# One tile's senders in every other step of the second edge block: from an on-chip table by one-hot products instead of a gather

## The chip, the cores and the metric

The kernel runs on one core of a Trainium2 chip. Its time is the device time of one execution in microseconds (us), less is better. The time before is the median of three runs, 14309.52 us (14305.86 to 14312.04). The profile is of one more execution, 14309.83 us, whose span from the first to the last instruction is 14307.7 us.

## The reference

A graph of 12,500 nodes and 412,500 edges, sorted by receiver. First a graph convolution (two layers, sums over edges of 16-wide rows), then an interaction network: encoders for nodes and edges, two edge blocks each followed by a node block, and a decoder. The change touches the second edge block:

```
def _mlp(x, w0, b0, w1, b1):
    return jax.nn.silu(x @ w0 + b0) @ w1 + b1
...
for s in range(S):                       # S = 2, D = H = 64
    ce = jnp.concatenate([e, n[senders], n[receivers]], axis=-1)
    e = e + _ln(_mlp(ce, edge_blk_w0[s], ...), ...)
    agg = jax.ops.segment_sum(e.astype(jnp.float32), receivers, num_segments=num_nodes)
    cn = jnp.concatenate([n, agg.astype(n.dtype)], axis=-1)
    n = n + _ln(_mlp(cn, node_blk_w0[s], ...), ...)
```

`ce @ w0` is taken apart: each node phase computes `n @ w0[64:128]` once a node into the DRAM table `ta_d` (12,544 rows of 64 floats), and `n @ w0[128:192]` into `tb_d`. An edge then needs the row of `ta_d` of its sender, which may be any node, and the row of `tb_d` of its receiver.

## The kernel before

Edges go through in tiles of 128 (one per partition), 8 tiles a step, 403 steps. The stages run one after the other: tables and weights; the convolution loop twice (`conv_loop`) with a node stage between; the node encoder; the first edge block (`block_loop("s0", 0, ...)`), a node phase, the second edge block (`block_loop("s1", 1, ...)`, about 10,030 to 14,100 us), and the last node phase with the decoder (`node_phase("n1", ...)`).

Inside an edge block each engine has its own program. `drive` (L662) calls each engine's `step(j, i, b)` for the first 19 steps unrolled, then in a loop on the engine itself, 8 steps a turn (b = 3 to 10), then for the tail. The order is written out by hand: in step j an engine works on several tiles' groups at different ages, `j - offset`, and waits on semaphores counted by `done` and `landed`. For the second block the offsets are: gathers 2 (`L_GA`), windows 2 (`L_BW`), the expansion `Pt` 3, PRE 4 (`L_PRE`), LN 6 (`L_LN`), SEG 8 (`L_SEG`), the store 9.

- POOL (L1004): 8 indirect DMAs a step (L1012), one a tile; each fetches 128 rows of `ta_d` by the 8 columns of `ix` into one of 8 buffers `gt`. It waits for `ix` (copied by DVE three steps ahead) and for the buffer's last reader.
- PE, in the order of its step: LN of group j-6 (L1157, L1159: the second layer); PRE of group j-4 (L1189: the gathered rows are turned into PSUM; L1195: the receivers' windows by the one-hots `Pt`; L1201: the edges' own part), which waits for the gathers of that group; SEG of group j-8 (L1211: sums over receivers by the one-hots `P`).
- DVE: the copy of `ix` (L1054), `Pt` (L1043), the one-hots `P` of group j-6 (L707; it waits for SEG of group j-8, which reads the same one of two buffers), then the layer norm: L1070, the Newton steps (L157 to L168), L1034.
- ACT: squares, the hidden layer's SiLU, the copy of the sums out of PSUM; its queue loads half of the windows, `s_z`, and stores the sums. SP's queue loads the other half and the one-hots' rows `dl`.

The convolution loop already takes 3 of its 8 tiles from a table in SBUF by one-hot products: the table in three bf16 parts whose sum is the float, 63 products of 128x128 by 128x224 a step (L903), one-hots by L813, and a selection among 14 candidates (L801, L807).

```
done(eng, p_seg, j, L_LN + 2)
onehot(eng, P[(b - L_LN) % 2], columns, j - L_LN).then_inc(v_p.sem, 1)
```

Of the kernel before, what the change touches and what calls it, by code (L numbers as in the profile page):

```python
# [7 lines left out]
ALU = mybir.AluOpType  # L8
# [4 lines left out]
C = 98  # L13
NP = 128 * C
G = 8
NIT = 404
# [9 lines left out]
GL, GN = 14, 7  # L26
ROUND = 12582912.0


# [31 lines left out]
def build(nc, a, out):  # L61
    ctx = ExitStack()
    with ctx:
# [10 lines left out]
        dl_d = dram("dl_d", (NTP * 128,), BF16)  # L74
        hp_d = dram("hp_d", (NIT, XP * 128), F16)
        gi_d = dram("gi_d", (NP,), I32)
        ti_d = dram("ti_d", (NP,), I32)
# [96 lines left out]

        room = NA[:, :, :, :].rearrange("p h c f -> p (h c f)")
        tab = room[:, 0:NB * TABW].rearrange("p (q e) -> p q e", e=TABW)
# [221 lines left out]
        def weights():  # L398

            with ExitStack() as c:  # L400
# [12 lines left out]
                srch = srch.bitcast(I32)  # L413
                hpb = room[:, behind + 2 * NIT * XP:behind + 2 * NIT * XP + NIT * XP // 2].bitcast(F16)
                d_sh, v_hp, v_dl = mark("d_sh"), mark("v_hp"), mark("v_dl")
                w1t = [sbuf(c, f"w1t{i}", [128, 64]) for i in range(6)]
# [34 lines left out]
                def sp(eng):  # L451
# [30 lines left out]
                    eng.dma_start(hp_d.rearrange("j e -> (j e)").rearrange("(p n) -> p n", p=128), hpb[:, :]).then_inc(d_out.sem, 16)  # L482
                    eng.wait_ge(*v_xs(1))
                    eng.dma_start(xs_d.rearrange("(p c) f -> p (c f)", p=128),
                                  xs[:, :, :].rearrange("p c f -> p (c f)")).then_inc(d_out.sem, 16)
                    eng.wait_ge(*d_out(16 * (6 + 3 * len(SPLITS))))
                    eng.wait_ge(*d_w(16 * N_SP))
# [94 lines left out]

                def row_of(eng, to, node):

                    eng.tensor_scalar(to[:, :], node, 1.0 / GL, -(GL - 1) / (2.0 * GL), ALU.mult, ALU.add)
# [27 lines left out]
                def dve(eng):  # L613
# [4 lines left out]
                    for s in range(2):  # L618
# [5 lines left out]
                    eng.wait_ge(*d_sh(32))  # L624
                    row_of(eng, rown, srch[:, :])
                    eng.tensor_copy(hpb[:, :], rown[:, :]).then_inc(v_hp.sem, 1)
                    eng.drain()
                    row_of(eng, rown, colT[:, :].bitcast(I32))
                    eng.scalar_tensor_tensor(out=colT[:, :], in0=rown[:, :], scalar=-float(GL), in1=colT[:, :].bitcast(I32),
                                             op0=ALU.mult, op1=ALU.add)  # L630
                    for n in range(C // DC):
# [62 lines left out]
        def halves(eng, m, j, off, n):  # L694

            v = (j - off) * 2 + n
            if not isinstance(v, int) or v > 0:
                eng.wait_ge(m.sem, v + m.base)

        def settle(eng, sem):  # L700

            eng.sem_inc(sem, 1)
# [3 lines left out]
        def onehot(eng, P, columns, j):  # L706
# [11 lines left out]
        v_r, v_rest, a_part = [mark(f"e_{n}") for n in ("vr", "vrest", "apart")]  # L718
        p_u, v_red, v_tab = [mark(f"e_{n}") for n in ("pu", "vred", "vtab")]
        p_pe, a_he, p_xe, a_sqe, v_lne, p_zt, a_zt = [  # L720
            mark(f"e_{n}") for n in ("ppe", "ahe", "pxe", "asqe", "vlne", "pzt", "azt")]
# [15 lines left out]
        def conv_loop(tag, table, blank=False):  # L737
# [6 lines left out]
            with ExitStack() as c:  # L744
# [187 lines left out]
        def block_loop(tag, blk, seg_d):  # L932
# [14 lines left out]
            with ExitStack() as c:  # L947
# [23 lines left out]
                else:  # L971
                    sq, R = many("sq", [128, G, 64]), [r[:, :, :] for r in many("R", [128, G, 64])]
                wide = 2 * G if enc else G

                def windows(eng, which, j, b, first):
# [10 lines left out]

                def sp(eng):
                    def step(j, i, b):
                        if stage(j, L_DL) and (b - L_DL) % 2 == 0:
                            h = ((b - L_DL) // 2) % 2  # L990
                            done(eng, v_pt, j, L_DL + 3)
                            settle(eng, s_m[0])
                            eng.dma_start(dl[h][:, :], dl_d[bass.ds((j - L_DL) * (G * 128), 2 * G * 128)].partition_broadcast(128)
                                          ).then_inc(s_dl[h].sem, 16)
                        if stage(j, 0) and enc:
                            done(eng, p_pe, j, 2)
                            settle(eng, s_m[0])
                            eng.dma_start(at[b % 2][:, :], a["attr_t"][bass.ds(j, 1), :, :].rearrange("o p n -> p (o n)")
                                          ).then_inc(s_at[b % 2].sem, 16)
                        if stage(j, L_BW):  # L1000
                            windows(eng, mybir.EngineType.SP, j, b, 0)
                    drive(eng, step, L_BW)

                def pool(eng):  # L1004
                    def step(j, i, b):
                        if stage(j, L_GA):
# [11 lines left out]
                def dve(eng):  # L1018
# [8 lines left out]
                    else:  # L1027
                        for k in range(C):
                            eng.scalar_tensor_tensor(out=AG[:, k, :], in0=e_be[2][:, :], scalar=cnt[:, k:k + 1],
                                                     in1=AG[:, k, :], op0=ALU.mult, op1=ALU.add)  # L1030

                    def scaled(out, x, y):
# [18 lines left out]
                    def step(j, i, b):  # L1051
                        if stage(j, 0):
                            landed(eng, s_g, G, i, b, 5)
                            eng.tensor_copy(ix[(b + 3) % 8][:, :], srcT[:, bass.ds((j + 3) * G, G)]).then_inc(v_ix.sem, 1)  # L1054
# [8 lines left out]
                        if not enc and stage(j, L_LN):  # L1063
                            sums_onehot(j, b)
                        if enc and stage(j, E_V):
                            done(eng, a_sqe, j, E_V)
                            eng.reduce_sum(ss[:, G:2 * G], sqe, axis=AX.X)
# [85 lines left out]
                def pe(eng):  # L1153
# [8 lines left out]
                    def turned(out, rows):  # L1162
# [4 lines left out]
                        return last  # L1167

                    def step(j, i, b):
                        if stage(j, L_LN):  # L1170
# [12 lines left out]
                        if stage(j, L_PRE):  # L1183
                            k = (b - L_PRE) % 2
                            done(eng, a_h, j, PRE_X)
                            landed(eng, s_g, G, i, b, L_PRE)
                            rows = gt[(b - L_PRE) % 8][:, :, :].rearrange("p s f -> p (s f)")
# [11 lines left out]
                            else:  # L1199
                                landed(eng, s_z, 1, i, b, L_PRE)  # L1200
                            eng.matmul(pre[k][:, :], zw[blk][:, :], zt[(b - L_PRE) % DZ][:, :],  # L1201
                                       start=False, stop=True, skip_group_check=True).then_inc(p_pre.sem, 1)
                        if stage(j, L_SEG):
                            k = (b - L_SEG) % 2
# [26 lines left out]
                for k in range(8):  # L1231
                    s_g[k].passed(16 * G * turns(k, 8))
                for k in range(0 if enc else DZ):
# [296 lines left out]
        def node_phase(tag, seg_d, w0, b0, stage_i, edges=None, nxt=None):  # L1530

            with ExitStack() as c:
# [133 lines left out]
                def act(eng):  # L1666
                    warm(eng)

                    def go(s, n):
# [44 lines left out]
                def dve(eng):  # L1714
# [48 lines left out]
                    def go(s, n):  # L1763
# [133 lines left out]
```

## Time and profile before

| | before |
|---|---|
| median of 3 runs | 14309.52 us |
| the profiled execution | 14309.83 us |
| its span | 14307.7 us |
| PE busy | 12182.7 us, 85% |
| DVE busy | 10182.6 us, 71% |
| POOL busy | 10595.2 us, 74% |
| ACT busy | 3401.4 us, 24% |
| moved by DMA | 1647.85 MB, mean 115 GB/s |

Busy shares are averages over stages with different limits. Busy time of PE is modelled for pipelined matmuls, so the starts of one group and the next say more than the durations. The granted clock is given as a share of 2.4 GHz; 0.5 is the lower level of 1.2 GHz.

### The profile page before, as it was taken

To read this page: it belongs to the slowest core of one execution; us is meant where nothing else is said; L and a number is where in the kernel's file an instruction comes from. 1 tells how busy PE (TensorE), PEld (TensorE's weight loads), DVE (VectorE), ACT (ScalarE), POOL (GpSimd) and SP (SyncE) were. 2 spreads that over 40 slices of the span, in tenths; PEclk is the share of its full clock that TensorE was granted. 3 is DMA by queue.
4 is the path that set the end of the run, shared out by engine and by line. 5 is a ranking of instruction groups with operands and counts; after the bars stand their busy time and mean duration, and the time that the engine had idled before them with its cause. 6 is when DMAs were issued, how large, how long until landed. Compare 5 with 4: busy or idle time off the path is not lost. (4 is left out here: it accounts for less than half of the span.)

```text
span 14307.7 us, 359707 instructions
## 1 busy us (share of the span) xinstructions
PE 12182.7 (85%) x110864; PEld 10334.1 (72%) x110864; DVE 10182.6 (71%) x29519; ACT 3401.4 (24%) x6407; POOL 10595.2 (74%) x11087
## 2 busy tenths in 40 slices
PE   4999999779999996899999999996677777777776
PEld 4999999779999995666666666664555555555554
DVE  7999999769999997677777777777555555555555
ACT  0111111111111111333333333333111111111112
POOL 6777777777777776677777777776777777777775
PEclk7999999889999997899999999998777777777776
DMA  4222222232222222566666666664555555555552
GB/s 120 54 53 53 53 53 53 47 76 54 54 54 53 53 53 51 152 174 174 172 174 173 173 174 174 173 173 130 141 144 144 144 145 146 144 145 144 145 145 70
DMA packets 1874926, 1647.85 MB, mean 115 GB/s; under 512 B 1263469, under 2 KB 1493585, under 8 KB 1873889
## 3 DMA queue, kind: packets, MB, share of 16 engines
q10 hardware_dynamic: 865330, 862.03, 18.4%
q1 hardware_dynamic: 653328, 505.75, 12.6%
q0 software_dynamic: 355872, 276.24, 12.2%
q14 instruction: 324, 2.65, 0.1%
q8 instruction: 72, 1.18, 0.0%
HBM read 1031.86 MB, written 622.30 MB: 116 GB/s over the span
## 5 line engine op out<-in xcount | busy, mean ns | idle before, releaser
L1012 POOL DMA_INDIRECT s_gt<-ta_d,s_ix x6448 | 6111.1, 948 | 2077.7 <-issue 1947.0
L903 PE MATMUL pair<-g_part,g_Oh 128*128 128x224 bf16 x50778 | 5004.4, 259 | 149.0 <-DVE g_Oh L813 144.6
L903 PEld LDWEIGHTS pair<-g_part,g_Oh 128*128 128x128 bf16 x50778 | 4811.1, 98 | 167.3 <-issue 139.3
L784 POOL DMA_INDIRECT g_gt<-xs_d,g_ix x2015 | 1941.6, 964 | 632.4 <-issue 609.2
L784 POOL DMA_INDIRECT g_gt<-ys_d,g_ix x2015 | 1941.6, 964 | 627.3 <-issue 604.4
L1189 PE MATMUL pair<-ident,s_gt 128*128 128x128 f32 x3224 | 622.7, 326 | 1063.6 <-DMA s_gt<-ta_d,s_ix 1062.9
L813 DVE TENSOR_SCALAR g_Oh<-g_dl,iog 128x384 bf16<-128x384 f16 x5642 | 1523.3, 328 | 0.0
L707 DVE TENSOR_TENSOR s_P<-psw,dlT 128x1024 f32<-128x1024 f32 x403 | 492.9, 1223 | 1372.0 <-PE psw L1211 1359.8
L1189 PEld LDWEIGHTS pair<-ident,s_gt 128*128 128x128 f32 x3224 | 441.1, 166 | 1188.2 <-issue 676.4
L1211 PEld LDWEIGHTS psw<-s_R,s_P 128*128 128x128 f32 x6448 | 1003.0, 236 | 329.8 <-issue 329.8
L1201 PE MATMUL pair<-s_z,zw 128*128 128x512 f32 x1612 | 1153.5, 804 | 0.0
L1100 ACT ACTIVATE s_hT<-pair 128x512 f32<-128x512 f32 x806 | 481.1, 597 | 2671.2 <-PE pair L1201 1528.2
L1157 PEld LDWEIGHTS pair<-e_w,s_hT 128*128 128x128 f32 x6448 | 849.2, 205 | 346.3 <-issue 335.1
L801 DVE SCALAR_TENSOR_TENSOR g_sel<-iow,kept,pair 128x224 f32<-128x224 f32 x2418 | 938.4, 444 | 117.6 <-PE pair L903 94.2
L1157 PE MATMUL pair<-e_w,s_hT 128*128 128x128 f32 x6448 | 987.4, 300 | 33.0 <-DVE s_R L1034 28.0
L707 DVE TENSOR_TENSOR g_P<-pair,dlT 128x1024 bf16<-128x1024 f32 x806 | 977.3, 1213 | 0.0
L1211 PE MATMUL psw<-s_R,s_P 128*128 128x64 f32 x6448 | 952.3, 313 | 2.2 <-DVE s_R L1034 1.5
L1211 PEld LDWEIGHTS psw<-NA,s_P 128*128 128x128 f32 x6448 | 785.6, 192 | 201.0 <-issue 197.6
L1195 PE MATMUL pair<-s_Pt,s_Bw 128*64 128x128 bf16 x19344 | 868.3, 253 | 8.2 <-DVE s_Pt L1043 8.2
L1112 ACT ACTIVATE s_sq<-pair 128x512 f32<-128x512 f32 x806 | 481.5, 597 | 1591.0 <-issue 1157.4
L1195 PEld LDWEIGHTS pair<-s_Pt,s_Bw 128*64 128x64 bf16 x19344 | 716.0, 131 | 186.5 <-issue 185.5
L873 ACT ACTIVATE g_Rp<-g_R 128x128 bf16<-128x128 f32 x806 | 249.6, 310 | 2396.2 <-DVE g_R L828 2367.5
(348 smaller groups left out, 15104.9 us busy)
## 6 DMA issues: line engine op xcount, KB each, us to landing
s_dl<-dl_d SPq DMA_DIRECT2D x404, 512.0 KB
seg_d<-s_sg ACTq DMA_DIRECT2D x403, 512.0 KB
seg_d<-g_sg ACTq DMA_DIRECT2D x806, 192.0 KB
s_Bw<-tb_d ACTq DMA_DIRECT2D x3224, 48.0 KB
s_Bw<-tb_d SPq DMA_DIRECT2D x3224, 48.0 KB
s_gt<-ta_d,s_ix POOLq DMA_INDIRECT x6448
e_d<-s_rT ACTq DMA_DIRECT2D x403, 256.0 KB
s_z<-e_d ACTq DMA_DIRECT2D x403, 256.0 KB
```

Source lines behind the costliest of these rows:

```text
L707: return eng.tensor_tensor(P[:, :, :], bc(columns.rearrange("p (o e) -> p o e", o=1), [128, G, 128]), bc(dlT[:, bass.ds(j * G, G)].rearran ...
L784: eng.indirect_dma_start(out=gt[k][:, s, :], out_offset=None, in_=table[:, :], in_offset=bass.IndirectOffsetOnAxis(ap=ix[k][:, s:s + 1], a ...
L801: last = eng.scalar_tensor_tensor(out=own[:, t, :, :], in0=bc(iow[:, 0:GL].rearrange("p (f l) -> p f l", f=1), [128, FG, GL]), scalar=colT ...
L813: last = eng.tensor_scalar(Oh[t % 2][:, g, :], dl[h][:, t % 2 * XP * 128:(t % 2 + 1) * XP * 128], iog[:, g:g + 1], None, ALU.is_equal)
L903: last = eng.matmul(near_out(k, t), Oh[k][:, g, 128 * t:128 * t + 128], part[n][:, g, :, :].rearrange("p f l -> p (f l)"), start=g == 0 an ...
L1012: eng.indirect_dma_start(out=gt[k][:, s, :], out_offset=None, in_=ta_d[:, :], in_offset=bass.IndirectOffsetOnAxis(ap=ix[k][:, s:s + 1], ax ...
L1112: eng.activation(sq[k][:, :, :].rearrange("p s f -> p (s f)"), xs_[k][:, :], ACT.Square).then_inc(a_sq.sem, 1)
L1157: eng.matmul(out[:, 128 * q:128 * q + 128], h[:, 128 * q:128 * q + 128], w[:, :], start=q == 0, stop=False, skip_group_check=True)
L1189: eng.matmul(pre[k][:, 128 * q:128 * q + 128], rows[:, 128 * q:128 * q + 128], ident[:, :], start=q == 0, stop=False, is_transpose=True, s ...
L1195: eng.matmul(pre[k][64 * h:64 * h + 64, 128 * q:128 * q + 128], Bw[(b - L_PRE) % 4][:, t, 64 * n:64 * n + 64], Pt[k][:, 128 * t:128 * t + ...
L1201: eng.matmul(pre[k][:, :], zw[blk][:, :], zt[(b - L_PRE) % DZ][:, :], start=False, stop=True, skip_group_check=True).then_inc(p_pre.sem, 1)
L1211: last = eng.matmul(psw[:, FS * t:FS * t + FS], P[k][:, s, :], RB[:, z8:9 + k:8 + k - z8, s, :] if enc else R[k][:, s, :], start=True, sto ...
```

## The change

In the second edge block, in every even step from step 16 on (`PICK`, `FIRST`), the last of the 8 tiles is not gathered. The node table is held in SBUF instead, where the node rows and their sums (`NA`) stand otherwise: as 14 groups of 128 rows of 7 nodes (`RN`, `RL`), in three bf16 parts. A node's row of 7 and its place among the 7 are worked out in the weights stage (`hr_d`, `cr_d`). For a chosen group DVE makes 14 one-hots of 128x128 out of a broadcast row (in the step of that group), PE multiplies them by the three parts in 42 products of 448 columns (21 in the step after, 21 in the next, between PRE and SEG), and DVE takes the one of 7 candidates in the step three later, behind the one-hots `P`. PRE of the group, four steps after, waits for that. `NA` is saved to DRAM at the block's start and fetched back in the last node phase; the table's parts are built in steps 8 to 14. The other edge block is unchanged.

```diff
+RL, RN = 7, 14
+PICK, BANK, FIRST = (0, 2, 4, 6), (0, 1, 0, 1), 16
...
+                    row_of(eng, rown, srch[:, :], RL)
+                    eng.tensor_copy(hrb[:, :], rown[:, :]).then_inc(v_hp.sem, 1)
...
+        def chosen(j, b, off):
+
+            return stage(j, off) and (b - off) % 8 in PICK and (not isinstance(j, int) or j - off >= FIRST)
...
-                        eng.dma_start(seg64_d[:, NT - 96:NT, :], bc(none_d.rearrange("w (o f) -> w o f", o=1), [128, 96, 64])
+                        eng.dma_start(seg64_d[:, NT - 160:NT, :], bc(none_d.rearrange("w (o f) -> w o f", o=1), [128, 160, 64])
...
                 def sp(eng):
+                    def table_loads(j, i, b):
+
+                        if isinstance(j, int) and j == 3:
+                            eng.wait_ge(*v_sums(1))
+                            eng.dma_start(na_d, room).then_inc(s_kept.sem, 16)
+                        if isinstance(j, int) and 6 <= j < 6 + RN // 2:
+                            for g in (2 * (j - 6), 2 * (j - 6) + 1):
+                                counted(eng, v_tab, g - 3)
+                                eng.dma_start(raw[g % 4][:, :, :], ta_d.rearrange("(p c) f -> p c f", p=128)[:, g * RL:(g + 1) * RL, :]
+                                              ).then_inc(s_table[g % 4].sem, 16)
+                        if chosen(j, b, -1):
+                            n = chosen_before(i, b, -1)
+                            counted(eng, v_oh, n)
+                            settle(eng, s_m[0])
+                            eng.dma_start(row[BANK[PICK.index((b + 1) % 8)]][:, :].rearrange("p (o e) -> p o e", o=1),
+                                          hr_d[bass.ds(j + 1, 1), (XP - 1) * 128:XP * 128].partition_broadcast(128)).then_inc(s_row.sem, 16)
...
-                            for s in range(G):
+                            for s in range(G - 1 if not enc and chosen(j, b, L_GA) else G):
...
+                    def table_part(g):
+
+                        x = raw[g % 4][:, :, :].rearrange("p l f -> p f l")
+                        eng.wait_ge(*s_table[g % 4](16 * (g // 4 + 1)))
+                        eng.tensor_copy(part[0][:, g, :, :], x)
+                        eng.drain()
+                        eng.tensor_tensor(left, x, part[0][:, g, :, :], ALU.subtract)
+                        eng.drain()
+                        eng.tensor_copy(part[1][:, g, :, :], left)
+                        eng.drain()
+                        eng.tensor_tensor(part[2][:, g, :, :], left, part[1][:, g, :, :], ALU.subtract).then_inc(v_tab.sem, 1)
+                        eng.drain()
+
+                    def on_chip(j, i, b):
+
+                        if isinstance(j, int) and 8 <= j < 8 + RN // 2:
+                            eng.wait_ge(*s_kept(16))
+                            table_part(2 * (j - 8))
+                            table_part(2 * (j - 8) + 1)
+                        if chosen(j, b, 3):
+                            n, k = chosen_before(i, b, 3), (b - 3) % 8
+                            h = BANK[PICK.index(k)]
+                            eng.wait_ge(*s_column(16))
+                            counted(eng, p_near, n + 1)
+                            done(eng, p_pre, j, 3 + 8)
+                            eng.scalar_tensor_tensor(
+                                out=own, in0=bc(iow[:, 0:RL].rearrange("p (f l) -> p f l", f=1), [128, 64, RL]),
+                                scalar=column[:, bass.ds(j - 3, 1)], in1=near[h].rearrange("p (f l) -> p f l", l=RL),
+                                op0=ALU.is_equal, op1=ALU.mult).then_inc(v_sel.sem, 1)
+                            eng.drain()
+                            eng.reduce_sum(gt[k][:, G - 1, :], own, axis=AX.X).then_inc(v_near.sem, 1)
+                        if chosen(j, b, 0):
+                            n = chosen_before(i, b, 0)
+                            h = BANK[PICK.index(b % 8)]
+                            counted(eng, s_row, n + 1, 16)
+                            counted(eng, p_near, n - same_bank(b, 0))
+                            for g in range(RN):
+                                last = eng.tensor_scalar(Oh[h][:, g, :], row[h][:, :], iorun[:, g:g + 1], None, ALU.is_equal)
+                            last.then_inc(v_oh.sem, 1)
...
                         if not enc and stage(j, L_LN):
                             sums_onehot(j, b)
+                        if not enc:
+                            on_chip(j, i, b)
...
+                    def products(h, first, end):
+
+                        for g, n in itertools.product(range(first, end), range(3)):
+                            last = eng.matmul(near[h], Oh[h][:, g, :], part[n][:, g, :, :].rearrange("p f l -> p (f l)"),
+                                              start=g == 0 and n == 0, stop=g == RN - 1 and n == 2, skip_group_check=True)
+                        return last
+
+                    def on_chip(j, i, b):
+
+                        if chosen(j, b, 2):
+                            products(BANK[PICK.index((b - 2) % 8)], RN // 2, RN).then_inc(p_near.sem, 1)
+                        if chosen(j, b, 1):
+                            n = chosen_before(i, b, 1)
+                            eng.wait_ge(*v_tab(RN))
+                            counted(eng, v_oh, n + 1)
+                            counted(eng, v_sel, n - same_bank(b, 1))
+                            products(BANK[PICK.index((b - 1) % 8)], 0, RN // 2)
...
-                            landed(eng, s_g, G, i, b, L_PRE)
+                            rows_landed(eng, i, b, L_PRE)
+                            if not enc and chosen(j, b, L_PRE):
+                                counted(eng, v_near, chosen_before(i, b, L_PRE) + 1)
...
+                        if not enc:
+                            on_chip(j, i, b)
                         if stage(j, L_SEG):
...
+                    if dec:
+                        eng.wait_ge(*s_first(32))
+                        eng.dma_start(room_na, na_d).then_inc(s_back.sem, 16)
...
                             av, sv = agg[:, g:g + m, :], AG[:, g:g + m, :]
+                            eng.wait_ge(*s_back(16))
```

`rows_landed` counts 7 gathers instead of 8 for the chosen groups. `room` is the whole of `NA`; `settle` only counts up a semaphore.

## Rows read from the trace of the kernel before

**Rows 1.** Windows, three stretches: us, busy us of each engine, PEclk, DMA share, GB/s.

```profile
10700.00:11100.00 400.00, 293.95 (x2202) 227.09 (x2201) 206.79 (x680) 70.70 (x120) 302.56 (x320) 0.73 0.54 145
6200.00:9500.00 3300.00, 3038.83 (x24377) 2226.07 (x24377) 2336.13 (x6587) 1299.94 (x1975) 2497.15 (x2634) 0.98 0.61 173
1800.00:2200.00 400.00, 398.22 (x4482) 395.91 (x4480) 362.64 (x1012) 69.98 (x190) 303.70 (x317) 1.00 0.23 53
```

**Rows 2.** Waits, 10,500 to 13,500 us: total us, times, longest us.

```profile
DVE s_P L707 <- PE psw L1211: 1009.6, 233, 9.2
PE pair L1189 <- DMA s_gt<-ta_d,s_ix: 785.5, 224, 7.2
POOL s_gt L1012 <- issue: 718.5, 2357, 0.3
...
DVE s_ix L1054 <- issue: 118.7, 38, 4.1
```

**Rows 3.** Timeline of POOL near the block's end: start us, us, instruction.

```profile
14050.04 0.94 POOL L1012 DMA_INDIRECT s_gt<-ta_d,s_ix  x1 [0.30 <-issue]
...
14067.51 0.94 POOL L1012 DMA_INDIRECT s_gt<-ta_d,s_ix  x1 [0.30 <-issue]
```

**Rows 4.** Timeline of PE, one step of the second block at the upper clock.

```profile
12036.89 0.66 PE L1189 MATMUL pair<-ident,s_gt 128*128 128x128 f32 x4 [1.35 <-DMA s_gt<-ta_d,s_ix]
...
12037.48 0.86 PE L1195 MATMUL pair<-s_Pt,s_Bw 128*64 128x128 bf16 x24
...
12038.27 1.12 PE L1201 MATMUL pair<-s_z,zw 128*128 128x512 f32 x2
...
12039.23 1.89 PE L1211 MATMUL psw<-s_R,s_P 128*128 128x64 f32 x16
...
12040.96 1.11 PE L1157 MATMUL pair<-e_w,s_hT 128*128 128x128 f32 x8
...
12042.00 0.39 PE L1159 MATMUL pair<-e_b1s,ones 3*128 3x512 bf16 x1
```

**Rows 5.** Timeline of PE, one step of the convolution loop.

```profile
1503.96 6.21 PE L903 MATMUL pair<-g_part,g_Oh 128*128 128x224 bf16 x63
1510.00 0.36 PE L915 MATMUL psw<-g_Rp,g_P 128*128 128x48 bf16 x8
```

**Rows 6.** Timeline of PE in the second block: LN after SEG; a step at the lower clock.

```profile
12011.11 1.11 PE L1157 MATMUL pair<-e_w,s_hT 128*128 128x128 f32 x8
...
12017.09 1.09 PE L1189 MATMUL pair<-ident,s_gt 128*128 128x128 f32 x4 [4.55 <-DMA s_gt<-ta_d,s_ix]
...
12027.19 1.11 PE L1189 MATMUL pair<-ident,s_gt 128*128 128x128 f32 x4
```

**Rows 7.** Timeline of DVE, the same stretch.

```profile
12011.43 1.23 DVE L707 TENSOR_TENSOR s_P<-psw,dlT 128x1024 f32<-128x1024 f32 x1 [1.70 <-PE psw L1211]
12012.57 0.68 DVE L1070 TENSOR_REDUCE s_ss<-s_sq 128x8 f32<-128x512 f32 x1
...
12016.89 0.16 DVE L1054 COPY s_ix<-srcT 128x8 int32 x1
12016.96 0.48 DVE L1043 TENSOR_SCALAR s_Pt<-s_dl,iop 128x1024 bf16<-128x1024 bf16 x1
```

**Rows 8.** Groups of the convolution loop, 1,000 to 2,500 us: busy us, mean ns, idle before.

```profile
L813 DVE TENSOR_SCALAR g_Oh<-g_dl,iog 128x384 bf16<-128x384 f16 x1659 | 453.4, 330 | 0.0
...
L801 DVE SCALAR_TENSOR_TENSOR g_sel<-iow,kept,pair 128x224 f32<-128x224 f32 x708 | 274.7, 444 | 7.0
```

**Rows 9.** Timeline of DVE in the convolution loop, four one-hots in a row.

```profile
1508.11 1.00 DVE L813 TENSOR_SCALAR g_Oh<-g_dl,iog 128x384 bf16<-128x384 f16 x4
```

**Rows 10.** Timeline of PE, first edge block: two of 49 stops of 1.2 us and more.

```profile
6267.74 0.65 PE L1165 MATMUL pair<-ident,NA 128*128 128x128 f32 x4 [1.37 <-DVE s_rT L1059]
...
9395.78 0.63 PE L1165 MATMUL pair<-ident,NA 128*128 128x128 f32 x4 [1.20 <-DVE s_rT L1059]
```

**Rows 11.** DMA issues by line: KB of one, us to landing.

```profile
tab_d<-NA SPq DMA_DIRECT2D x1, 3354.0 KB, 9.3
```

More of the change, by code:

```diff
@@ L75, in build @@
         hp_d = dram("hp_d", (NIT, XP * 128), F16)
+        hr_d = dram("hr_d", (NIT, XP * 128), F16)
+        cr_d = dram("cr_d", (128, NIT))
+        na_d = dram("na_d", (128, 2 * C * 64))
         gi_d = dram("gi_d", (NP,), I32)
@@ L414, in weights @@
                 hpb = room[:, behind + 2 * NIT * XP:behind + 2 * NIT * XP + NIT * XP // 2].bitcast(F16)
+                behind += 2 * NIT * XP + NIT * XP // 2
+                hrb = room[:, behind:behind + NIT * XP // 2].bitcast(F16)
+                crb = room[:, behind + NIT * XP // 2:behind + NIT * XP // 2 + NIT]
                 d_sh, v_hp, v_dl = mark("d_sh"), mark("v_hp"), mark("v_dl")
@@ L482, in sp @@
                     eng.dma_start(hp_d.rearrange("j e -> (j e)").rearrange("(p n) -> p n", p=128), hpb[:, :]).then_inc(d_out.sem, 16)
+                    eng.wait_ge(*v_hp(3))
+                    eng.dma_start(hr_d.rearrange("j e -> (j e)").rearrange("(p n) -> p n", p=128), hrb[:, :]).then_inc(d_out.sem, 16)
+                    eng.dma_start(cr_d, crb).then_inc(d_out.sem, 16)
                     eng.wait_ge(*v_xs(1))
@@ L485, in sp @@
                                   xs[:, :, :].rearrange("p c f -> p (c f)")).then_inc(d_out.sem, 16)
-                    eng.wait_ge(*d_out(16 * (6 + 3 * len(SPLITS))))
+                    eng.wait_ge(*d_out(16 * (8 + 3 * len(SPLITS))))
                     eng.wait_ge(*d_w(16 * N_SP))
@@ L581, in split, with row_of @@
                             left = rest[n][k]
-                def row_of(eng, to, node):
-                    eng.tensor_scalar(to[:, :], node, 1.0 / GL, -(GL - 1) / (2.0 * GL), ALU.mult, ALU.add)
+                def row_of(eng, to, node, length):
+                    eng.tensor_scalar(to[:, :], node, 1.0 / length, -(length - 1) / (2.0 * length), ALU.mult, ALU.add)
                     eng.drain()
@@ L624, in dve @@
                     eng.wait_ge(*d_sh(32))
-                    row_of(eng, rown, srch[:, :])
+                    row_of(eng, rown, srch[:, :], GL)
                     eng.tensor_copy(hpb[:, :], rown[:, :]).then_inc(v_hp.sem, 1)
                     eng.drain()
-                    row_of(eng, rown, colT[:, :].bitcast(I32))
+                    row_of(eng, rown, srch[:, :], RL)
+                    eng.tensor_copy(hrb[:, :], rown[:, :]).then_inc(v_hp.sem, 1)
+                    eng.drain()
+                    row_of(eng, rown, colT[:, :].bitcast(I32), GL)
                     eng.scalar_tensor_tensor(out=colT[:, :], in0=rown[:, :], scalar=-float(GL), in1=colT[:, :].bitcast(I32),
                                              op0=ALU.mult, op1=ALU.add)
+                    eng.drain()
+                    own_col = colT.rearrange("p (j t) -> p t j", t=XP)[:, XP - 1, :]
+                    eng.tensor_scalar(crb, own_col, float(RL), -float(RL), ALU.is_ge, ALU.mult)
+                    eng.drain()
+                    eng.tensor_tensor(crb, crb, own_col, ALU.add).then_inc(v_hp.sem, 1)
                     for n in range(C // DC):
@@ L698, in halves, with chosen_before, counted @@
                 eng.wait_ge(m.sem, v + m.base)
+        def chosen(j, b, off):
+            return stage(j, off) and (b - off) % 8 in PICK and (not isinstance(j, int) or j - off >= FIRST)
+        def chosen_before(i, b, off):
+            return len(PICK) * (i + (b - off) // 8 - FIRST // 8) + PICK.index((b - off) % 8)
+        def counted(eng, m, n, each=1):
+            if not isinstance(n, int) or n > 0:
+                eng.wait_ge(m.sem, n * each + m.base)
         def settle(eng, sem):
@@ L719, in build @@
         p_u, v_red, v_tab = [mark(f"e_{n}") for n in ("pu", "vred", "vtab")]
+        v_oh, p_near, v_sel, v_near, v_sums, s_kept, s_column, s_row, s_back = [mark(f"e_{n}") for n in (
+            "voh", "pnear", "vsel", "vnear", "vsums", "skept", "scolumn", "srow", "sback")]
+        s_table = [mark(f"e_stable{n}") for n in range(4)]
         p_pe, a_he, p_xe, a_sqe, v_lne, p_zt, a_zt = [
@@ L973, in block_loop, with rows_landed, same_bank @@
                 wide = 2 * G if enc else G
+                if not enc:
+                    held = RN * RL * 64 // 2
+                    part = [room[:, n * held:n * held + held].bitcast(BF16).rearrange("p (g f l) -> p g f l", g=RN, l=RL) for n in range(3)]
+                    Oh = [room[:, 3 * held + n * RN * 64:3 * held + (n + 1) * RN * 64].bitcast(BF16).rearrange("p (g e) -> p g e", g=RN)
+                          for n in range(2)]
+                    own, left = [room[:, 3 * held + 2 * RN * 64 + n * RL * 64:3 * held + 2 * RN * 64 + (n + 1) * RL * 64]
+                                 .rearrange("p (f l) -> p f l", l=RL) for n in range(2)]
+                    near = [ps[4 + n][:, 0:RL * 64] for n in range(2)]
+                    raw = many("raw", [128, RL, 64], n=4)
+                    row = many("row", [128, 128], F16)
+                    column = sbuf(c, f"{tag}_column", [128, NIT])
+                    iorow, iorun = sbuf(c, f"{tag}_iorow", [128, 1]), sbuf(c, f"{tag}_iorun", [128, RN])
+                def rows_landed(eng, i, b, off):
+                    k, gen = (b - off) % 8, i + (b - off) // 8
+                    if enc or k not in PICK or isinstance(gen, int) and gen < FIRST // 8:
+                        landed(eng, s_g, G, i, b, off)
+                    else:
+                        eng.wait_ge(s_g[k].sem, (gen + 1) * (16 * (G - 1)) + 16 * (FIRST // 8) + s_g[k].base)
+                def same_bank(b, off):
+                    n = PICK.index((b - off) % 8)
+                    return 0 if BANK[n] == BANK[n - 1] else 1
                 def windows(eng, which, j, b, first):
@@ L1001, in step @@
                             windows(eng, mybir.EngineType.SP, j, b, 0)
+                        if not enc:
+                            table_loads(j, i, b)
+                    if not enc:
+                        eng.dma_start(column[:, :], cr_d).then_inc(s_column.sem, 16)
                     drive(eng, step, L_BW)
@@ L1030, in dve @@
                                                      in1=AG[:, k, :], op0=ALU.mult, op1=ALU.add)
+                        eng.drain().then_inc(v_sums.sem, 1)
+                        eng.tensor_scalar(iorow[:, :], iop[:, :], float(RN), None, ALU.mult)
+                        eng.drain()
+                        eng.tensor_scalar(iorun[:, :], iow[:, 0:RN], iorow[:, 0:1], None, ALU.add)
+                    def table_part(g):
[4 more added lines that the diff above has]
+                        eng.tensor_tensor(left, x, part[0][:, g, :, :], ALU.subtract)
+                        eng.drain()
+                        eng.tensor_copy(part[1][:, g, :, :], left)
+                        eng.drain()
+                        eng.tensor_tensor(part[2][:, g, :, :], left, part[1][:, g, :, :], ALU.subtract).then_inc(v_tab.sem, 1)
+                        eng.drain()
@@ L1052, in step @@
                         if stage(j, 0):
-                            landed(eng, s_g, G, i, b, 5)
+                            rows_landed(eng, i, b, 5)
                             eng.tensor_copy(ix[(b + 3) % 8][:, :], srcT[:, bass.ds((j + 3) * G, G)]).then_inc(v_ix.sem, 1)
@@ L1064, in step @@
                             sums_onehot(j, b)
+                        if not enc:
+                            on_chip(j, i, b)
                         if enc and stage(j, E_V):
@@ L1202, in step @@
                                        start=False, stop=True, skip_group_check=True).then_inc(p_pre.sem, 1)
+                        if not enc:
+                            on_chip(j, i, b)
                         if stage(j, L_SEG):
@@ L1231, in block_loop @@
                 for k in range(8):
-                    s_g[k].passed(16 * G * turns(k, 8))
+                    s_g[k].passed(16 * G * turns(k, 8) - (0 if enc or k not in PICK else 16 * (turns(k, 8) - FIRST // 8)))
                 for k in range(0 if enc else DZ):
```

3 lines of the change are left out of this document (2 added, 1 removed).

## The prediction

> **What bounds the kernel now.** I read the windows of the page first, to separate the stages, then the waits inside the second edge block, then the timelines of its engines. In the second edge block (about 10,030 to 14,100 us) TensorE is busy three quarters of the time at a mean granted clock of 0.73, while in the first edge block that clock is 0.98 and in the convolution loop 1.00 [rows 1]. The reader is to see in the waits that TensorE stands still for one thing above all, the landing of the gathered rows (785.5 us in 3,000), that DVE waits for TensorE's sums (L1211, 1009.6 us), and that POOL waits for nothing but its own next instruction [rows 2]. POOL issues one gather every (14067.51 - 14050.04) / 14 = 1.248 us without a pause [rows 3]. So POOL sets the pace: 8 gathers a step, 9.98 us; 64 in a turn of the loop of 8 steps, 79.9 us. Every other engine has slack.
>
> **What the change removes.** From step 16 on, every even step issues 7 gathers instead of 8: 194 fewer. A turn of the loop then holds 60 gathers, 74.9 us, and there are 194 / 4 = 48.5 turns. If POOL stayed the bound the whole change would be worth 194 x 1.248 = 242 us. The question is what the replacement costs TensorE and DVE, and whether it stands in their chain.
>
> **TensorE's new work.** One step at the upper clock level, 2.4 GHz, from starts to starts [rows 4]: PRE (turns, windows, the product with `zw`) 12036.89 to 12039.23, 2.34 us; SEG (the sums, L1211) to 12040.96, 1.73; LN (L1157, L1159) to the end at 12042.39, 1.43. Together 5.5 us of 9.98. The change adds 42 products of 128x448 for each chosen step, 21 in one step and 21 in the next. Their nearest rows are the 63 products of 224 columns in the convolution loop: (1510.00 - 1503.96) / 63 = 95.9 ns each [rows 5], 2.34 columns a nanosecond, about one for each clock. So 448 columns are 189 ns (bounds: 96, if the width cost nothing, and 192, twice the row). 21 x 0.189 = 3.97 us, and TensorE's step becomes 9.44 us against POOL's mean 9.36. TensorE alone would therefore not lose anything, at the upper level and without waits. But two waits come with the change.
>
> **The wait for the chosen rows.** It is the term that decides. DVE builds its one-hot `P` (L707) only when SEG of the same step is over, since `P` is double buffered and SEG frees it: TensorE's next LN starts at 12011.11, DVE's L707 at 12011.43 [rows 6, 7], so 0.32 after what I call S, the start of LN. `on_chip` comes behind that one-hot. In odd steps it selects and adds up the seven candidates of the tile of step j-3, and PRE of TensorE's very next step waits for that (`v_near`), with only LN in between. Counted from S: 0.32; L707 to the next start, 12011.43 to 12012.57, 1.14 [rows 7]; the selection of 448 elements out of PSUM: 0.444 us for 224 [rows 8] and 1.23 for 1024 (L707) give 0.98 ns an element, so 0.66 (bounds 0.44 and 0.89); the reduction, 0.68 for 512 (L1070) [rows 7], so 0.62 for 448; 0.15 for the hand-over (SEG's modelled end to L707's start is about that). Sum 2.89 us after S. Without it PRE would begin 1.4 us after S. TensorE so stands for 1.46 us in every second step, and behind its waiting PRE are queued the products, SEG and the next LN; DVE's next `P` waits for that SEG, so nothing runs ahead. This step takes 2.89 + 2.34 + 3.97 + 1.73 = 10.93 us.
>
> **The wait for the one-hots.** In even steps DVE makes 14 one-hots of 128 behind `P`. Four of 384 take 1.00 us, one 0.33 [rows 8, 9], so 0.223 each; the slope from 384 to 1024 elements (0.48, L1043 [rows 7]) is 0.23 ns, so 0.163 for 128 (bounds 0.074, a third, and 0.223). 14 x 0.163 = 2.28; ready at 0.32 + 1.14 + 2.28 + 0.15 = 3.89 after S. TensorE reaches its first 21 products 1.43 + 2.34 = 3.77 after S. Wait 0.1 us (0 to 1.0). This step takes 3.89 + 3.97 + 1.73 = 9.59 us.
>
> Two steps: 20.52 us, against 2 x 9.98 = 19.97 before. Four such pairs are 82.1, already 2.2 above 79.9, with POOL waiting.
>
> **The loop's head.** At the top of each turn DVE stands 118.7 / 38 = 3.1 us for nothing the profile shows [rows 2]. Today its slack takes that. After the change the step before it is one with one-hots: L707 at 0.32, 1.14, one-hots 2.28, from L1070 to the next `ix` copy 12012.57 to 12016.89, 4.32 [rows 7], 3.1, then 0.55 for `ix` and `Pt`: the next `P` can start 11.7 after S, while TensorE is ready for it at 9.59 + 0.32 = 9.91. 1.8 us late, and the selection in that step with it. A turn: 83.9 us.
>
> **The clock.** A stop of 1.46 us four times a turn can cost clock. In the first edge block, 6,200 to 9,500 us, TensorE stood 49 times for 1.2 us or longer [rows 10], of which the first and the last are shown; after 24 of them the 24 window products of L1195 that follow took longer than the 0.86 us of [rows 4]: the lower level, 1.2 GHz, had set in. Of the 32 stops of 1.3 to 1.6 us 11 were followed by such a fall, of the 6 of 2.5 us and longer 5. The mean granted clock of 0.98 there [rows 1] is 0.02 x 3300 = 66 us of lost work, over some 30 slow spells 2.2 us each. I price a turn at 3 x 11/32 x 2.2 for the ordinary stops and 2.2 for the longer one behind the loop's head, 1.46 + 1.8 = 3.3 us: 4.4 us (bounds 0 and, if each stop cost a spell, 4 x 2.2 = 8.8). A turn: 88.3 us.
>
> **Once only.** The table's three parts are built in steps 8 to 14: two groups a step, each four operations of 448, at most 0.68 us each, 5.4 us a step against DVE's idle 1009.6 / 300 = 3.4 [rows 2]: up to 14 us. Saving and restoring the 6,272 KB of node sums: 3,354 KB took 9.3 us [rows 11], so 17.4 us each, beside other transfers, 0 to 17. The new columns in the weights stage fall into DVE's wait for its gathers there. I take 12 us in all (0 to 30). The added broadcasts of one row of `hr_d` are 97 on each of two buffers, asked for two steps ahead; SP is held for the one-hots there, and its windows are needed three steps later: nothing.
>
> **Sum.** (88.3 - 79.9) x 48.5 = 407, and 12: +419 us on the profiled execution's 14309.83 us (span 14307.7; the median of the runs is 14309.52, the same): 14,730 us, 2.9% slower.
>
> **Rivals.** (a) The chain is as above, but the clock stays at 2.4 GHz. With the loop's head late 4.0 x 48.5 + 12 = +206, 14,516 us; with it hidden 2.2 x 48.5 + 12 = +119, 14,430. For it: 21 of 32 such stops cost no clock, and the products keep TensorE denser than the first edge block does. Against: four stops a turn are over three times as many. (b) The other side, faster: DVE is early enough that PRE waits for nothing, if `P` did not wait for SEG. Then TensorE's 9.44 a step rule, 75.5 a turn: -4.4 x 48.5 + 12 = -201, 14,109 us. It decides from the point where the chosen rows come within 1.4 us of S. Against it: L707 alone, behind S, ends after that, and DVE's waits name SEG [rows 2]. (c) A wide product costs hardly more than one of 224 columns, 96 ns: 21 take 2.0 us, the pair 10.93 + 9.59 - 2 x 1.97 = 16.6, POOL rules again with 74.9 a turn: -5.0 x 48.5 + 12 = -230, 14,080 us. Against: it would need almost two columns a clock. The Trainium skill bears on it ("TensorE: Matmul & The Clock Gate", Back-to-back issue gap): in a sustained stream it puts a matmul of 128 columns at some 81 ns and one of 512 at 131, which would be, as an estimate on a straight line, 123 ns for 448 and again a POOL-bound turn. For 224 columns that line gives 93.5 ns, and the trace, at 95.9, cannot tell it from the page's other formula (columns over 2.4, and 2.5 ns: 95.8). (d) The stops keep TensorE at the lower level for long: a step without products then takes 12017.09 to 12027.19, 10.10 us [rows 6]. If the mean granted clock were 0.85, 0.15 x 84 = 12.6 us more a turn: (96.5 - 79.9) x 48.5 + 12 = +817, 15,127 us. (e) All lower bounds at once: one-hots early (9.44), selection 0.44 (10.71), no lost clock, head hidden: 80.6 a turn, +34, with nothing once only at the edge of no change.
>
> **Chances.** Forecast 0.60; (a) 0.20; (d) 0.08; (b) 0.05; (c) 0.03; (e) 0.04. A measurement of this kernel tells about 0.2% (29 us) from no change. Faster is (b) and (c), 0.08; within it (e), 0.04; slower 0.88. The range takes in the forecast, (a) and the bounds of the clock's price: 14,390 to 14,990 us; it leaves out (b), (c), (e) and (d).
>
> **What would show it.** In the profile of after: TensorE's L1189 waits for DVE's reduction in about 194 steps, 1.4 us each; POOL shows idle time that is not "issue", released by `s_ix`; the turn is near 88 us; the granted clock of the block is above 0.73 and below 1.00; a product takes 0.19 us. The one-hots' own time and the lateness behind the loop's head can be read from DVE's timeline. The prediction is wrong if POOL still issues without a pause, or if TensorE's PRE starts right behind LN in even steps.

## The result and the profile after

The changed kernel takes 14699.45 us (median of 8, 14687.23 to 14706.0) against 14313.74 us before (8 runs beside them): a ratio of 1.0269 (95% interval 1.0258 to 1.028). Slower, by 386 us. 14,730 was forecast. The profiled execution's span is 14712.1 us.

The windows of the second edge block of the changed kernel (columns as in [rows 1]):

```profile
11000.00:13600.00 2600.00, 2340.20 (x17917) 1539.19 (x17916) 1635.78 (x5891) 409.40 (x707) 1676.64 (x1766) 0.96 0.50 131
```

The granted clock was 0.73 before [rows 1] and is 0.96 now; TensorE's busy share was 73% and is 90%. A turn of 8 steps takes 88.2 us, 80.0 before (from the first and the last `P` of DVE in 10,700 to 13,700 us, in either trace). The waits there (total us, times, longest us), 10,700 to 13,900 us:

```profile
DVE s_P L739 <- PE psw L1360: 779.0, 253, 5.7
POOL s_gt L1093 <- issue: 772.8, 2069, 4.6
...
POOL s_gt L1093 <- DVE s_ix L1179: 356.6, 111, 7.3
PE pair L1336 <- DVE s_gt L1147: 286.2, 145, 3.5
...
PE pair L1299 <- DVE NA L1154: 28.3, 54, 0.8
```

[Rows 2] showed TensorE's PRE (L1189, now L1336) waiting for the gathers, 785.5 us. That row is gone. PRE now waits for DVE's reduction (L1147), 286.2 / 145 = 2.0 us on average in every chosen step, and POOL, which waited for nothing, waits for DVE's `ix`. Two steps of TensorE:

```profile
12004.32 1.11 PE L1284 MATMUL pair<-e_w,s_hT 128*128 128x128 f32 x8
12005.37 0.39 PE L1286 MATMUL pair<-e_b1s,ones 3*128 3x512 bf16 x1
12007.31 0.63 PE L1336 MATMUL pair<-ident,s_gt 128*128 128x128 f32 x4 [1.56 <-DVE s_gt L1147]
...
12009.62 4.13 PE L1299 MATMUL pair<-NA 128*128 128x448 bf16 x21
12013.59 1.89 PE L1360 MATMUL psw<-s_R,s_P 128*128 128x64 f32 x16
12015.33 1.11 PE L1284 MATMUL pair<-e_w,s_hT 128*128 128x128 f32 x8
...
12016.68 0.66 PE L1336 MATMUL pair<-ident,s_gt 128*128 128x128 f32 x4
...
12018.06 1.13 PE L1348 MATMUL pair<-s_z,zw 128*128 128x512 f32 x2
12019.25 4.15 PE L1299 MATMUL pair<-NA 128*128 128x448 bf16 x21
```

and DVE over the same steps:

```profile
12004.64 1.23 DVE L739 TENSOR_TENSOR s_P<-psw,dlT 128x1024 f32<-128x1024 f32 x1 [1.03 <-PE psw L1360]
12005.78 0.67 DVE L1142 SCALAR_TENSOR_TENSOR NA<-iow,s_column,pair 128x448 f32<-128x448 f32 x1
12006.55 0.62 DVE L1147 TENSOR_REDUCE s_gt<-NA 128x64 f32<-128x448 f32 x1
...
12015.64 1.23 DVE L739 TENSOR_TENSOR s_P<-psw,dlT 128x1024 f32<-128x1024 f32 x1 [3.62 <-PE psw L1360]
12016.78 2.41 DVE L1154 TENSOR_SCALAR NA<-s_row,s_iorun 128x128 bf16<-128x128 f16 x14
```

The reader is to follow one chain: SEG ends, LN starts at 12004.32 (S), `P` at 12004.64, the selection at 12005.78, the reduction ends at 12007.17, PRE starts at 12007.31, 2.99 us after S. The 21 products take (12013.59 - 12009.62) / 21 = 0.189 us each. The loop's head, first on DVE, then on TensorE:

```profile
11363.65 0.17 DVE L1179 COPY s_ix<-srcT 128x8 int32 x1 [2.43 <-issue]
...
11364.29 1.22 DVE L739 TENSOR_TENSOR s_P<-psw,dlT 128x1024 f32<-128x1024 f32 x1
```

```profile
11366.86 0.66 PE L1336 MATMUL pair<-ident,s_gt 128*128 128x128 f32 x4 [3.04 <-DVE s_gt L1147]
11367.44 0.95 PE L1342 MATMUL pair<-s_Pt,s_Bw 128*64 128x128 bf16 x24
11368.33 2.08 PE L1348 MATMUL pair<-s_z,zw 128*128 128x512 f32 x2
```

TensorE stops for 3.04 us, and the product with `zw` behind that takes 2.08 us instead of 1.13: the lower level has set in.

### The profile page after: what moved, and what is told of

It is laid out like the page before. It is cut to its first block and busy times, and to the rows that moved or that the text cites. A ratio compares the mean times of both kernels' runs of the same rounds, so it can differ in the third digit from the quotient of the medians.

```text
span 14712.1 us, 381778 instructions
## 1 busy us (share of the span) xinstructions
PE 13180.2 (90%) x119012; PEld 10667.0 (73%) x119012; DVE 10894.7 (74%) x32687; ACT 3386.5 (23%) x6407; POOL 10429.9 (71%) x10893
## 3 DMA queue, kind: packets, MB, share of 16 engines
q0 software_dynamic: 349664, 269.87, 11.7%
## 5 line engine op out<-in xcount | busy, mean ns | idle before, releaser
L1093 POOL DMA_INDIRECT s_gt<-ta_d,s_ix x6254 | 5941.2, 950 | 2588.4 <-issue 2031.5
L1299 PE MATMUL pair<-NA 128*128 128x448 bf16 x8148 | 1655.7, 360 | 42.9 <-DVE NA L1154 37.0
L1299 PEld LDWEIGHTS pair<-NA 128*128 128x128 bf16 x8148 | 801.2, 100 | 1072.8 <-issue 292.5
L1232 ACT ACTIVATE s_sg<-psw 128x1024 f32<-128x1024 f32 (+1 forms) x806 | 651.0, 808 | 2053.6 <-PE psw L1360 2048.2
L1348 PE MATMUL pair<-s_z,zw 128*128 128x512 f32 x1612 | 1005.1, 708 | 0.0
L1284 PE MATMUL pair<-e_w,s_hT 128*128 128x128 f32 x6448 | 923.6, 287 | 27.8 <-DVE s_R L1159 24.4
L1336 PE MATMUL pair<-ident,s_gt 128*128 128x128 f32 x3224 | 537.2, 292 | 414.3 <-DVE s_gt L1147 380.7
L1360 PEld LDWEIGHTS psw<-s_R,s_P 128*128 128x128 f32 x6448 | 791.4, 194 | 46.3 <-issue 10.9
L1179 DVE COPY s_ix<-srcT 128x8 int32 (+1 forms) x806 | 148.4, 185 | 877.6 <-DMA s_gt<-ta_d,s_ix 758.9
L1360 PE MATMUL psw<-NA,s_P 128*128 128x128 f32 x6448 | 789.5, 276 | 2.0 <-DVE s_P L739 2.0
```

The costliest lines, as they stand in the source:

```text
L1232: eng.activation(sg[k][:, :], psw[:, 0:G * FS], ACT.Copy).then_inc(a_seg.sem, 1)
L1284: eng.matmul(out[:, 128 * q:128 * q + 128], h[:, 128 * q:128 * q + 128], w[:, :], start=q == 0, stop=False, skip_group_check=True)
L1299: last = eng.matmul(near[h], Oh[h][:, g, :], part[n][:, g, :, :].rearrange("p f l -> p (f l)"), start=g == 0 and n == 0, stop=g == RN - 1 ...
L1336: eng.matmul(pre[k][:, 128 * q:128 * q + 128], rows[:, 128 * q:128 * q + 128], ident[:, :], start=q == 0, stop=False, is_transpose=True, s ...
L1360: last = eng.matmul(psw[:, FS * t:FS * t + FS], P[k][:, s, :], RB[:, z8:9 + k:8 + k - z8, s, :] if enc else R[k][:, s, :], start=True, sto ...
```

## The experiments

The theory is that two waits behind DVE's `P`, and the clock that TensorE loses in them, cost the time. The rival is the load: TensorE's 42 products for each pair. Except where it is said otherwise each is an edit of the changed kernel. Turns are measured as above.

**Selection and one-hots ahead of `P`.**

```diff
+                        if not enc:
+                            on_chip(j, i, b)
                         if not enc and stage(j, L_LN):
                             sums_onehot(j, b)
-                        if not enc:
-                            on_chip(j, i, b)
```

> DVE does all of on_chip (selection and one-hots) ahead of the one-hots P instead of behind them; nothing else changes. Theory of the waits: both waits go, TensorE's step is 9.4 us, a turn of the loop 75.5 to 76.5 us instead of 88, the granted clock of the block near 1.00, and the time about 14,150 us (14,110 to 14,220), under the kernel before. Rival, the load: TensorE's 42 products for each pair and a clock that they cannot hold are the cost, the order on DVE is nothing: 14,600 to 14,700 us.

Measured 14133.43 us, 0.987 of before (0.9854 to 0.9887); a turn of 76.0 us. Its windows:

```profile
11000.00:13600.00 2600.00, 2575.93 (x20818) 1751.58 (x20816) 1891.01 (x6841) 461.48 (x820) 1968.83 (x2071) 1.00 0.55 153
```

The same instructions as in the changed kernel, and TensorE is busy 99% at the upper level. The load as a cause falls: with it the time would not have moved. What is left is a stop behind the loop's head, 0.7 us on average (27.3 us in 39 stops, 10,700 to 13,700 us).

**Products ahead of PRE** (TensorE alone; DVE as changed). The call of the second 21 products is moved from `on_chip` to just ahead of PRE:

```diff
+                        if not enc and chosen(j, b, 2):
+                            products(BANK[PICK.index((b - 2) % 8)], RN // 2, RN).then_inc(p_near.sem, 1)
                         if stage(j, L_PRE):
...
-                        if chosen(j, b, 2):
-                            products(BANK[PICK.index((b - 2) % 8)], RN // 2, RN).then_inc(p_near.sem, 1)
```

> DVE as in the changed kernel; TensorE does the second 21 products of a group ahead of PRE instead of behind it (the first 21 stay behind PRE). Theory of the waits: LN and 21 products, 5.4 us, lie between S and PRE, more than the 2.9 us that the chosen rows take and the 4.7 us behind the loop's head, so PRE finds them ready: a turn of 76 to 77.5 us, 14,140 to 14,230 us, though every instruction is the same. Rival, the load: 14,600 to 14,700 us.

Measured 14166.99 us (0.9895; 0.9879 to 0.9912), a turn of 76.6 us. DVE is as late as before: in the step shown its reduction ends at 12017.42, 2.85 us after S, as in the changed kernel (12007.17 - 12004.32). But TensorE reaches PRE only 5.34 us after S, and does not stop there:

```profile
12014.57 1.11 PE L1284 MATMUL pair<-e_w,s_hT 128*128 128x128 f32 x8
...
12015.93 4.15 PE L1299 MATMUL pair<-NA 128*128 128x448 bf16 x21
12019.91 0.60 PE L1336 MATMUL pair<-ident,s_gt 128*128 128x128 f32 x4
```

The wait costs nothing because 21 products now lie in front of it. This separates the wait from DVE's work.

**Only the selection ahead.** `on_chip` is cut in two; the one-hots stay behind `P`.

```diff
+                        if not enc:
+                            on_chip(j, i, b)
                         if not enc and stage(j, L_LN):
                             sums_onehot(j, b)
                         if not enc:
-                            on_chip(j, i, b)
+                            on_chip_hots(j, i, b)
```

> Only the selection (and its reduction) goes ahead of P; the 14 one-hots stay behind it. Theory of the waits, with the selection as the term that decides: TensorE's PRE no longer stops, the wait for the one-hots (0.1 to 0.2 us every second step) stays, a turn of 76 to 77.5 us, 14,150 to 14,230 us. Rival, the one-hots (2.4 us of DVE behind P) are the larger cost: over 14,500 us. Rival, the load: 14,600 to 14,700 us.

Measured 14365.49 us (1.0033; 1.002 to 1.0045), a turn of 80.8 us: outside every expectation. Once a turn TensorE still stops:

```profile
12075.43 0.39 PE L1291 MATMUL pair<-e_b1s,ones 3*128 3x512 bf16 x1
12078.26 1.11 PE L1341 MATMUL pair<-ident,s_gt 128*128 128x128 f32 x4 [2.45 <-DVE s_gt L1147]
12079.31 1.49 PE L1347 MATMUL pair<-s_Pt,s_Bw 128*64 128x128 bf16 x24
12080.73 2.08 PE L1353 MATMUL pair<-s_z,zw 128*128 128x512 f32 x2
12082.59 4.97 PE L1304 MATMUL pair<-NA 128*128 128x448 bf16 x21
```

I had forgotten that the selection, wherever it stands in its step, comes after the loop's head when that step is the turn's first: the prediction's own terms, 11.7 us after S plus 1.3 for selection and reduction and 0.15, make 13.1, and TensorE wants the rows at 9.59 + 1.4 = 11.0. From its end the lower level lasts some 6 us: PRE takes 12082.59 - 12078.26 = 4.33 us instead of the 2.34 at the upper level [rows 4], and the 21 products 4.97 instead of 4.13.

**Only the one-hots ahead.** The two calls of the last edit exchanged.

> The reverse: only the 14 one-hots go ahead of P, the selection stays behind it. Theory of the waits: the stops of 1.5 us at PRE stay and with them the lost clock, a turn of 86.5 to 88 us, 14,620 to 14,700 us. Rival, the one-hots: under 14,300 us. Rival, the load: as the changed kernel, 14,650 to 14,700 us, so this run tells only the one-hots apart.

Measured 14453.69 us (1.0096; 1.008 to 1.0113), a turn of 82.5 us. The stops of some 1.56 us at PRE are all there, as expected, but the time is some 170 us under the expectation:

```profile
11000.00:13600.00 2600.00, 2395.39 (x19224) 1624.22 (x19223) 1751.53 (x6318) 439.57 (x759) 1801.29 (x1899) 0.99 0.51 141
```

The clock holds. I counted the products with `zw` over 1.3 us behind each stop, 10,700 to 13,700 us. In the changed kernel all 34 stops of 2 us and more were followed by the lower level, and 34 of 102 shorter ones; here 4 of 12 and 10 of 133. I had overlooked that the one-hots ahead of `P` also bring DVE out of the loop's head earlier: no stop is longer than 2.3 us, where the changed kernel has one of 3.0 to 3.5 in every turn. So the turn is 5.7 us shorter, of which shorter stops at PRE are only 1.5 us (6.4 a turn instead of 7.9) and the wait for the one-hots 0.8; most of the rest is what the granted clock gives back, 0.99 instead of 0.96: 0.03 of a turn, some 2.6 us. The long stop behind the loop's head costs more than its own length.

**The odd steps chosen.** `PICK = (1, 3, 5, 7)`, nothing else.

> The chosen steps are the odd ones (193 of them), so the step of DVE before the loop's head is one with a selection (shorter, and TensorE's next step is the long one). Theory of the loop's head: DVE comes out of the head at 10.8 us after S, TensorE is ready for it at 11.2; no stop of 3 us is left, the four of 1.5 us stay, and the clock is lost only behind these: a turn of 82.8 to 85 us, 14,480 to 14,590 us. Rival, the head is nothing and the short stops cost the clock: 14,650 to 14,710 us.

Measured 14497.17 us (1.0127; 1.011 to 1.0144), a turn of 83.7 us, as the theory of the loop's head has it. No stop of 2 us is left; 26 of 143 short ones are followed by the lower level, and the windows say 0.99:

```profile
11000.00:13600.00 2600.00, 2399.39 (x18891) 1591.09 (x18890) 1719.80 (x6212) 432.23 (x747) 1763.71 (x1864) 0.99 0.49 138
```

The four numbers of `PICK` changed by one, and 200 us come back: the work is the same but for one group, and another kind of step meets the head.

**All 8 gathers.** The eighth of a chosen step goes to a buffer `extra`.

```diff
-                            for s in range(G - 1 if not enc and chosen(j, b, L_GA) else G):
-                                eng.indirect_dma_start(out=gt[k][:, s, :],
+                            for s in range(G):
+                                aside = s == G - 1 and not enc and chosen(j, b, L_GA)
+                                eng.indirect_dma_start(out=extra[k][:, :] if aside else gt[k][:, s, :],
...
```

> The changed kernel with all 8 gathers in every step: the eighth of a chosen step goes to a buffer that nobody uses, and PRE waits for it. Theory of the waits: POOL's 79.9 us a turn lie under the 88 of the chain, so the 194 gathers cost nothing there and taking them away saved nothing: 14,690 to 14,720 us, the time of the changed kernel. Rival, POOL still counts for something: each gather 1.25 us dearer, up to 14,940 us.

Measured 14662.03 us (1.0243; 1.0226 to 1.026), a turn of 87.0 us. With 194 gathers more it is not slower but 37 us faster than the changed kernel, outside its expectation on the low side. That the gathers removed bought nothing there is shown. It is a little faster because fewer short stops are followed by the lower level (19 of 104; behind the long ones it is all 34 again): 15 falls fewer in 34 turns, at an estimated 1.8 us each (see the clock below), are 0.8 us a turn, and 37 / 48.5 is 0.8. What decides which stops these are is open.

**Once only.** No step chosen; the rest of the change stays.

```diff
-            return stage(j, off) and (b - off) % 8 in PICK and (not isinstance(j, int) or j - off >= FIRST)
+            return False
```

> No step is chosen: all 8 tiles are gathered and no product, one-hot or selection is made, but the table is built, the sums are saved and fetched back, and the weights stage works out the new columns. What is left over the kernel before is the once-only part. By the prediction's term 12 us (14,328); by the trace of the changed kernel, where the weights stage ends 5 us later, the second block starts 13 us later and the last node phase is 8 us longer, 20 to 30 us (14,336 to 14,346). Rival, it is all hidden: 14,316.

Measured 14341.17 us (1.0019; 1.0009 to 1.0029): 28 us. The two copies of the node sums took 19 us each, near the 17.4 sized from [rows 11]:

```profile
na_d<-NA SPq DMA_DIRECT2D x1, 6272.0 KB, 19.3
NA<-na_d ACTq DMA_DIRECT2D x1, 6272.0 KB, 19.0
```

**Both.** DVE's order of the first experiment and TensorE's of the second.

> DVE does on_chip ahead of P and TensorE does the second 21 products ahead of PRE. Both waits and the one behind the loop's head are covered twice: TensorE without a stop at the upper clock, a turn of 75.2 to 75.8 us, 14,100 to 14,135 us, a little under each of the two alone (14,133 and 14,167). If POOL's 74.9 us and TensorE's 75.2 get into each other's way: no faster than 14,133.

Measured 14097.52 us (0.9849; 0.9833 to 0.9865), a turn of 75.2 us, the fastest of all and faster than both kernels.

```profile
11000.00:13600.00 2600.00, 2594.01 (x21022) 1768.27 (x21021) 1916.34 (x6921) 480.54 (x829) 1967.81 (x2075) 1.00 0.55 154
```

TensorE is busy 99.8% of that stretch. POOL's 60 gathers take 74.9 us, by 1.248 each, and TensorE's own work about as much: little is left to win here by order alone.

## Why the prediction was right, and where a term was off

- **What bounded the kernel, and no longer does**: POOL. Shown by the waits of after, and by the kernel with all 8 gathers, which is no slower.
- **TensorE's work**: 0.189 us a product and 9.44 a step were forecast; 0.189, and 75.2 / 8 = 9.40 in the kernel without stops. Rival (c) falls, and with it the estimate of 123 ns beside it, for the measurement decides: a product of 448 columns takes 189 ns, about twice the 95.9 of 224 [rows 5].
- **The wait for the chosen rows**: 2.89 us after S forecast, 2.99 measured; selection 0.67 (0.66 forecast), reduction 0.62 (0.62). The stop is 1.56 us, 1.46 forecast. That it stands in the chain is shown twice, by DVE's order and by TensorE's.
- **The wait for the one-hots**: 14 in 2.41 us to the last one's end, and in the shown step TensorE's products start 0.23 us late; 2.28 and 0.1 were forecast.
- **The loop's head**: DVE 1.8 us late, the stop 3.3 us; measured 3.04 in the row shown, 3.0 to 3.5 in all 34 turns. Shown as a cause by the odd steps.
- **The clock**: 4.4 us a turn priced. A turn of after is 88.2 us; TensorE's work 75.2, its stops at PRE 7.9 and at the products 0.8, so 4.3 are left. The granted clock of 0.96 accounts for 0.04 x 88.2 = 3.5 of them; the other 0.8 are not assigned. The number of falls is as priced, 68 in 34 turns or two a turn (3 x 11/32 and 1), each worth some 1.8 us where 2.2 were taken. The rule behind that number does not hold, so that the share of short stops came out as priced (34 of 102; 11 of 32) is luck: I priced each stop by its length alone, and stops of the same 1.56 us cost clock 10 times in 133 in one kernel and 34 in 102 in another. With the same price, and with the loop's head overlooked, I missed the run with only the one-hots ahead by 170 us. Rival (a), that the clock holds, is false for this kernel and nearly true for two of its variants (0.99).
- **Once only**: 12 us forecast, 28 measured. The step of the prediction that failed is "the new columns in the weights stage fall into DVE's wait for its gathers". In the weights stage of after DVE starts on the first group of gathers 4.9 us later (82.72 us, where it was 77.87 in the trace of before), and the wait that follows shrinks only from 4.83 to 1.60 us:

```profile
81.61 0.42 DVE L647 TENSOR_SCALAR NA<-kept 128x404 f32<-128x404 f32 x1
82.10 0.69 DVE L649 TENSOR_TENSOR NA<-NA,kept 128x404 f32<-128x404 f32 x1
82.72 1.08 DVE L565 TENSOR_TENSOR hit<-NA,nodei 128x896 f32<-128x896 int32 x1
...
99.10 1.09 DVE L565 TENSOR_TENSOR hit<-NA,nodei 128x896 f32<-128x896 int32 x1 [1.60 <-DMA NA<-tab_d,tidx]
```

and the first convolution's gathers and products start 5.3 and 5.4 us later. Over the whole stage DVE's waits for the gathers are no shorter (14.3 us, 13.3 before; 77 to 215 us), since POOL's gathers in turn wait longer for DVE (5.9 us, 1.9 before): a wait in one place was not slack for the whole. The last node phase takes 7.8 us more from its first load to the end (207.7 against 199.9); DVE waits there 22.6 us for the first group's gathers, 14.1 before, and `NA` is being fetched in that time, though nothing shows that delay by itself. That makes some 13 of the 28; where the rest lies is open. One execution cannot tell it: in the profile of the once-only kernel some 10 us arise in the first edge block, whose work is unchanged.
- **The sum**: 407 for the turns and 12 were forecast, 386 measured (404 in the profiled execution). Read along that execution the 404 are 12.9 up to the start of the second block, 389.6 from there to its last PRE, 6.0 less from there to the last node phase (31 us, 37 before), and 7.8 more in it. By the turns as measured the block alone would be (88.2 - 80.0) x 48.5 = 398 longer, with the building of the table on top; why it is less, and where the 6.0 come from, is open. Part of the closeness is thus luck: the once-only term was too small, and these two effects stand against it.

## What to carry to other kernels

Before a bound engine is relieved by work on others, follow the new result from its producer to its consumer in the order of both queues: here the producer stood behind an instruction that waits for the step's end, and the consumer at the start of the next step, so a price of 1.5 us came up in every second step although neither engine was full. Moving one call turned +2.7% into -1.3% on DVE's queue and about -1% on TensorE's; both together gave -1.5%. And ask which kind of step meets the head of a loop.

## What the runs showed of the hardware

The lower clock level is not a matter of a stop's length alone: after stops of some 1.56 us it came in 34 of 102 cases in the changed kernel, in 10 of 133 with only the one-hots ahead and in 26 of 143 with the odd steps, while the stops of 3.0 to 3.5 us of the changed kernel were followed by it in all 34 cases. Nor is it the order of the instructions alone: with the odd steps, where every stop takes 1.47 to 1.57 us and every turn has the same order, the falls come singly or three stops running, and between them 9 or 10 stops in a row cost nothing. What else decides is open. And DVE's idle time at the head of a loop, which lay in DVE's slack before (118.7 us in [rows 2]), became the start of the most expensive stop of the turn as soon as that slack was used.
